# Two PSUM pools made one: scores and transposed scores share three two-bank slots, and one exponential covers a pair of heads

### Which function is being tuned?

```python
def sdpa(q, k, v):
    scores = jnp.einsum('bid,bjd->bij', q, k) * SCALE
    probs = jax.nn.softmax(scores, axis=2)
    return jnp.einsum('bij,bjd->bid', probs, v)

x = attention(ln32(x, ln1_s, ln1_b), ln32(x, ln1_s, ln1_b), Wq1, Wkv1, Wo1, bo1) + x
x = attention(ln32(x, ln2_s, ln2_b), context, Wq2, Wkv2, Wo2, bo2) + x
x = geglu_ff(ln32(x, ln3_s, ln3_b), Wff1, bff1, Wff2, bff2) + x
```

### What does the change do?

PSUM is laid out anew. Three slots of two banks (banks 0 to 5) are turned through by scores, transposed scores and the products of the later stages; bank 6 (`SMALL`) holds only `QM` and `TO`; bank 7 is `PV`. A pair of heads' transposed scores now fills the two banks of one slot, and one exponential reads both (1024 columns), where two of 512 columns stood. `QM` of the next step is placed right behind the weighing in the third quarter. The matmuls are the same in number and shape.

```diff
-        ST_BANKS, PV, SLOT_BANKS = (4, 5, 7), 6, 2
+        PV, SLOT_BANKS, RINGS, SMALL, ALONE = 7, 2, 3, 3, -1
...
-            quarters = [s_units(k + 1, (2, 3) if k == 0 else (3,)), s_units(k + 2, (0,)), [], s_units(k + 2, (2,))]
-            if k + 1 < STEPS:
-                quarters[2].append(("QM", k + 1))
-            quarters[2] += s_units(k + 2, (1,))
-            if k >= 1:
-                quarters[2].append(("TO", k - 1))
-            return quarters
+            return [s_units(k + 1, (2, 3) if k == 0 else (3,)), s_units(k + 2, (0,)), s_units(k + 2, (1,)), s_units(k + 2, (2,))]
...
-        SCHEDULE = [(u, 0 if u[0] in UNRINGED else 4) for u in SETUP] + [(u, 2) for u in LEAVING]
+        SCHEDULE = [(u, 0 if u[0] in UNRINGED else 4) for u in SETUP] + [(u, ALONE if u[0] == "QM" else RINGS) for u in LEAVING]
         for k in range(STEPS):
             for i in range(4):
-                SCHEDULE.append((("step", k, i), 0))
-                own, first = step_units(k)[i], int((k, i) in OWN_FIRST)
-                SCHEDULE += [(u, 0 if u[0] in UNRINGED else 2) for u in own[:first] + EXTRA.get((k, i), []) + own[first:]]
+                if i == 2 and k >= 1:
+                    SCHEDULE.append((("out", k - 1), 0))
+                SCHEDULE += [(("ST", k, i), RINGS), (("W", k, i), 0)]
+                if i == 2 and k + 1 < STEPS:
+                    SCHEDULE.append((("QM", k + 1), ALONE))
+                SCHEDULE += [(u, 0 if u[0] in UNRINGED else RINGS) for u in step_units(k)[i] + EXTRA.get((k, i), [])]
+                if i == 2 and k >= 1:
+                    SCHEDULE.append((("TO", k - 1), ALONE))
...
             if slots:
-                s = turn_of % slots
-                turn_of = s + 1
+                s = SMALL if slots == ALONE else turn_of % slots
+                turn_of = turn_of if slots == ALONE else s + 1
...
-            def transposed(k, i):
-                n = st_unit(k, i)
-                if n + 1 >= len(ST_BANKS):
-                    eng.wait_ge(exp_done, n + 2 - len(ST_BANKS))
+            def ST(u):
+                _, k, i = u
...
-                        mm_ = eng.matmul(ps[:, ST_BANKS[(n + t) % len(ST_BANKS)], P * kc:P * kc + P], kst[r, p, key:key + P],
-                                         qm[r, k % 2, q, :], start=True, stop=True)
-                mm_.then_inc(st_full, 2)
+                        mm_ = eng.matmul(ps[:, bank(u, t), P * kc:P * kc + P], kst[r, p, key:key + P], qm[r, k % 2, q, :], start=True, stop=True)
+                return mm_
...
-                eng.activation(probs[:, half, HP * t + q, :], ps[:, ST_BANKS[n % len(ST_BANKS)], :], ACT.Exp, scale=unfit[:, 0:1]).then_inc(exp_done, 1)
+                dst = probs[:, half, :, :].rearrange("p (t q) n -> p t q n", q=HP)[:, :, q, :]
+                eng.activation(dst, ps[:, bank(u):bank(u) + 2, :], ACT.Exp, scale=unfit[:, 0:1]).then_inc(slot_of(u), 1)
```

More of the change, by code:

```diff
@@ L154, in build @@
         m_ready, m2_ready = sem("m_ready"), sem("m2_ready")
-        st_full, exp_done, pv_full, out_copied = sem("st_full"), sem("exp_done"), sem("pv_full"), sem("out_copied")
+        pv_full, out_copied = sem("pv_full"), sem("out_copied")
         att_done, att2_done = sem("att_done"), sem("att2_done")
@@ L193, in build @@
                  (7, 1): [("L1K", 1), ("PV2", 0)], (7, 2): [("TO2", 0)], (7, 3): [("TA", 0, 1), ("L1K", 0), ("O", 0, 1)]}
-        OWN_FIRST = [(k, 2) for k in range(STEPS)] + [(GROUPS, 3)]
         AFTER = [("TO", STEPS - 1), ("TA", 1, 0), ("ON", 0, 1), ("O", 1, 0), ("T3", 0), ("L1G",), ("FF", 0, 0), ("G", 0, 0), ("T2", 1), ("H", 0, 0), ("Q2P", 1), ("N", 0, 0),
@@ L205, in build @@
         AFTER += [("LS", 0), ("LE", 0), ("N", 1, FC // 2 - 1), ("Y", 1), ("T4", 1), ("LT", 0), ("LS", 1), ("LV", 0), ("LE", 1), ("LT", 1), ("LQ", 0), ("LV", 1), ("LQ", 1), ("LN", 0), ("LN", 1)]
-        UNRINGED = ("step", "normed", "squares", "ON", "attended", "G", "H", "N", "Y", "LE", "LQ", "LN")
-        SCHEDULE = [(u, 0 if u[0] in UNRINGED else 4) for u in SETUP] + [(u, 2) for u in LEAVING]
+        UNRINGED = ("W", "out", "normed", "squares", "ON", "attended", "G", "H", "N", "Y", "LE", "LQ", "LN")
+        SCHEDULE = [(u, 0 if u[0] in UNRINGED else 4) for u in SETUP] + [(u, ALONE if u[0] == "QM" else RINGS) for u in LEAVING]
         for k in range(STEPS):
             for i in range(4):
-                SCHEDULE.append((("step", k, i), 0))
-                own, first = step_units(k)[i], int((k, i) in OWN_FIRST)
-                SCHEDULE += [(u, 0 if u[0] in UNRINGED else 2) for u in own[:first] + EXTRA.get((k, i), []) + own[first:]]
+                if i == 2 and k >= 1:
[6 more added lines that the diff above has]
+                    SCHEDULE.append((("TO", k - 1), ALONE))
         SCHEDULE += [(("attended",), 0)] + [(u, 0 if u[0] in UNRINGED else 3) for u in AFTER]
@@ L250, in selector @@
             return sel[:, 1 + 4 * (p % HG) + 2 * "qk".index(kind) + "hl".index(half), :]
[L252 to L257, removed]
         def rsqrt(eng, link, v, y_, w, h, scale, e, fused=True):
@@ L492, in QM @@
                 return mm_
-            def transposed(k, i):
-                G = k % GROUPS
+            def ST(u):
+                _, k, i = u
                 if i == 0:
                     emptied(eng, ("QM", k))
-                n = st_unit(k, i)
-                if n + 1 >= len(ST_BANKS):
-                    eng.wait_ge(exp_done, n + 2 - len(ST_BANKS))
-                half, _, q = head_of(i)
-                p = pair_of(G, q)
+                half, q = divmod(i, HP)
+                p = pair_of(k % GROUPS, q)
                 for kc in range(HALF):
@@ L515, in weigh @@
                 if kcs[0] == 0:
-                    eng.wait_ge(exp_done, st_unit(k, HG * (half + 1)))
+                    for q in range(HP):
+                        emptied(eng, ("ST", k, HP * half + q))
                 if half == 0 and kcs[0] == 0:
+                    if k == 0:
+                        eng.wait_ge(slot_free[SMALL], LENT[SMALL])
                     eng.wait_ge(pool_done, CONSTS_SET)
@@ L530, in weigh, with W @@
                     mm_.then_inc(pv_full, 1)
-            def step(k, i):
-                transposed(k, 2 * i)
+            def W(u):
+                _, k, i = u
                 kcs = (2 * (i % 2), 2 * (i % 2) + 1)
@@ L673, in _ @@
             fill = {"T1": T1, "tops": tops, "QP": QP, "KP": KP, "VP": VP, "KS": KS, "QS": QS, "K2P": K2P, "K2S": K2S, "V2": V2,
-                    "L1K": L1K, "L1G": L1G, "L1V": L1V, "S": S_, "QM": QM, "TO": TO, "TA": TA, "O": O, "T2": lambda u: turn(u, 0), "Q2P": Q2P,
+                    "L1K": L1K, "L1G": L1G, "L1V": L1V, "S": S_, "ST": ST, "QM": QM, "TO": TO, "TA": TA, "O": O, "T2": lambda u: turn(u, 0), "Q2P": Q2P,
                     "Q2S": Q2S, "S2": S2, "QM2": QM2, "ST2": ST2, "PV2": PV2, "TO2": TO2, "T3": lambda u: turn(u, 1),
@@ L686, in _ @@
             for u, slots in SCHEDULE:
[L687 to L692, removed]
+                if u[0] == "W":
+                    W(u)
                 elif u == ("attended",):
                     weigh(STEPS - 1, 1, range(HALF))
-                    eng.wait_ge(exp_done, st_unit(STEPS, 0))
+                    emptied(eng, ("TO", STEPS - 2))
                     eng.wait_ge(out_copied, STEPS)
@@ L806, in QM, with ST @@
                 if k >= 2:
-                    eng.wait_ge(st_full, st_unit(k - 1, 0))
+                    filled(eng, ("ST", k - 2, HG - 1))
                 eng.activation(qm[:, k % 2, :, :], ps[:, bank(u), 0:HP * P].rearrange("p (q n) -> p q n", q=HP), ACT.Copy).then_inc(slot_of(u), 1)
[L810 to L814, removed]
+            def ST(u):
+                _, k, i = u
+                half, q = divmod(i, HP)
+                filled(eng, u)
+                if q == 0 and k >= 1:
                     eng.wait_ge(pv_full, 2 * (k - 1) + half + 1)
-                eng.activation(probs[:, half, HP * t + q, :], ps[:, ST_BANKS[n % len(ST_BANKS)], :], ACT.Exp, scale=unfit[:, 0:1]).then_inc(exp_done, 1)
+                dst = probs[:, half, :, :].rearrange("p (t q) n -> p t q n", q=HP)[:, :, q, :]
+                eng.activation(dst, ps[:, bank(u):bank(u) + 2, :], ACT.Exp, scale=unfit[:, 0:1]).then_inc(slot_of(u), 1)
             def out_copy(k):
@@ L823, in out_copy @@
                 eng.activation(outT[:, k % 2, :], ps[:, PV, P * (k % 2):P * (k % 2) + P], ACT.Copy).then_inc(out_copied, 1)
[L825 to L829, removed]
             def turned(u, n):
@@ L893, in LQ @@
                 eng.activation(sq[:, i, :], y[:, i, :], ACT.Square, accum_out=ss1[:, i:i + 1]).then_inc(l_sq, 1)
-            drain = {"T1": T1, "QP": QP, "KP": KP, "K2P": K2P, "Q2P": Q2P, "KS": KS, "K2S": K2S, "QS": QS, "VP": VP, "V2": V2, "QM": QM, "L1G": L1G, "L1V": L1V,
+            drain = {"T1": T1, "QP": QP, "KP": KP, "K2P": K2P, "Q2P": Q2P, "KS": KS, "K2S": K2S, "QS": QS, "VP": VP, "V2": V2, "QM": QM, "ST": ST, "L1G": L1G, "L1V": L1V,
```

(4 more changed lines are left out.)

### What does the profiler show before the change?

How to read it: one execution, slowest core, us unless ns; L and a number is a source line. 1 busy time by engine, 2 the same in 40 slices (tenths; PEclk the granted TensorE clock), 3 DMA queues, 4 the chain that set the end, 5 groups by cost and what they waited for, 6 DMA issues and landing times.

```text
span 166.8 us, 3915 instructions; the slowest of 8 cores (164.5 to 166.8 us)
## 1 busy us (share of the span) xinstructions
PE 141.0 (85%) x1561; PEld 93.5 (56%) x1561; DVE 94.1 (56%) x226; ACT 93.8 (56%) x170; POOL 22.8 (14%) x65
## 2 busy tenths in 40 slices
PE   7937999999889898898989889987879889999740
PEld 2415584237544454555655657764768757899510
DVE  0397431789396688988596671453736147322262
ACT  3424345654789977977775858831823932225331
POOL 8405620000000000000052000007100001000061
PEclk9995699999999999999999999999999999999995
DMA  4899999900000000000000000000000000000001
GB/s 109 232 303 277 267 336 274 275 21 2 0 0 6 0 4 4 0 4 0 4 0 4 0 4 4 0 6 2 0 2 4 0 0 4 0 0 0 0 0 63
DMA packets 6273, 9.22 MB, mean 55 GB/s; under 512 B 752, under 2 KB 5232, under 8 KB 6000
## 3 DMA queue, kind: packets, MB, share of 16 engines
q1 hardware_dynamic: 5696, 8.63, 17.4%
q10 hardware_dynamic: 560, 0.35, 1.0%
HBM read 8.71 MB, written 0.26 MB: 54 GB/s over the span
## 4 chain that ended last, share of the span: by engine, by line
PE 47%; DVE 25%; ACT 9%; issue 6%; DMA 6%; POOL 4%; SPq 1%; DVEq 0%; POOLq 0%; ACTq 0%
PE ps L363 31%; DVE mm L1038 14%; DMA wkv<-in_Wkv 6%; PE ps L645 4%; PE ps L479 3%; ACT probs L817 3%; PE ps L527 2%; DVE klo L1002 1%; PE ps L619 1%; PE ps L508 1%; ACT kst L774 1%; SPq L286 1%; DVE mm L1118 1%; ACT khi L752 1%; DVE m_cols L1031 1%
## 5 line engine op out<-in xcount | busy, mean ns | idle before, releaser
L817 ACT ACTIVATE probs<-ps,unfit 128x512 f32<-128x512 f32 x64 | 40.4, 686 | 10.1 <-PE ps L508 9.6
L1038 DVE TENSOR_REDUCE mm<-ps 128x2 f32<-128x1024 f32 x32 | 38.7, 1220 | 8.8 <-PE ps L479 8.2
L527 PE MATMUL ps<-probs,v 128*32 128x128 f32 x512 | 20.4, 278 | 1.9 <-ACT outT L823 1.7
L363 PE MATMUL ps<-tok,wff 128*128 128x128 f32 x128 | 15.7, 277 | 0.0
L527 PEld LDWEIGHTS ps<-probs,v 128*32 128x32 f32 x512 | 12.2, 109 | 5.8 <-ACT probs L817 3.0
L363 PEld LDWEIGHTS ps<-tok,wff 128*128 128x128 f32 x128 | 15.2, 192 | 0.4
L479 PE MATMUL ps<-kst,qst 64*128 64x512 f16 x64 | 12.1, 386 | 3.3 <-DVE mm L1038 1.9
L262 POOL TENSOR_SCALAR half_var<-mv 128x1 f32<-128x1 f32 (+1 forms) x3 | 0.6, 191 | 93.6 <-DVE mv L936 86.5
L866 ACT ACTIVATE kst<-ps,cols 128x128 f32<-128x128 f32 x16 | 5.0, 363 | 14.0 <-PE ps L363 14.0
L508 PE MATMUL ps<-qm,kst 64*128 64x128 f16 x256 | 12.5, 217 | 0.2 <-ACT probs L817 0.2
L681 PE MATMUL ps<-ones_b 128*128 128x512 bf16 x35 | 11.1, 464 | 1.2 <-POOL ones_b L317 1.2
(11 more groups left out here) (194 smaller groups left out, 242.8 us busy)
## 6 DMA issues: line engine op xcount, KB each, us to landing
wff<-in_Wff SPq DMA_DIRECT2D x1, 2048.0 KB, 14.7
x<-in_x SPq DMA_DIRECT2D x4, 256.0 KB, 6.9
wkv<-in_Wkv SPq DMA_DIRECT2D x2, 512.0 KB, 10.1
wff<-in_Wff SPq DMA_DIRECT2D x1, 1024.0 KB, 17.1
rows<-in_rows SPq DMA_DIRECT2D x1, 640.0 KB, 12.0
sel<-in_sel SPq DMA_DIRECT2D x1, 544.0 KB, 10.7
wo<-in_Wo SPq DMA_DIRECT2D x2, 256.0 KB, 10.0
wq<-in_Wq ACTq DMA_DIRECT2D x1, 256.0 KB, 7.0
```

The lines of the kernel that those rows point to most:

```text
L363: mm_ = eng.matmul(out, lhs, rhs, start=(i == 0), stop=(i == len(terms) - 1))
L527: mm_ = eng.matmul(ps[VPAD * h:VPAD * h + VPAD, PV, P * (k % 2):P * (k % 2) + P], v1[:, key, HG * G + h, :], probs[:, half, h, P * kc:P * ...
L817: eng.activation(probs[:, half, HP * t + q, :], ps[:, ST_BANKS[n % len(ST_BANKS)], :], ACT.Exp, scale=unfit[:, 0:1]).then_inc(exp_done, 1)
L1038: eng.tensor_reduce(mm[:, k % 2, blk, q, :], ps[:, bank(u):bank(u) + 2, :], AX.X, ALU.max).then_inc(slot_of(u), 1)
```

### How long did it take before?

| | before |
|---|---|
| time, median of 3 | 169.57 us (168.93 to 169.78) |
| span of the profiled execution (core 4) | 166.8 us |
| spans of its eight cores | 164.5 to 166.8 us |
| PE busy | 141.0 us (85%) |
| VectorE busy | 94.1 us (56%) |
| ScalarE busy | 93.8 us (56%) |
| chain that ended last | PE 47%, DVE 25%, ACT 9%, issue 6%, DMA 6%, POOL 4% |
| attention steps | about 50 to 110 us of the span |

### Faster or slower?

Change in run time: +0.73%.

The kernel became slower, by less than 1%: 171.46 us against 169.78 us (medians of 21 executions each), and the ratio of the two is 1.0073 with a 95% interval of 1.0042 to 1.0103, that is 1.24 us more (0.7 to 1.7). The medians hold some executions in which one die ran at a lower clock; the ratio leaves them out.

What follows compares the result with a forecast made beforehand. No engine was held full; two slots, too few in the third quarter, put reduction and refill in series. Gains of 2.4 us over eight steps and 0.4 us from exponentials took 169.57 to about 166.8 us, range 164.5 to 170.2.

Steps and rivals of the forecast that it cites:

- nothing is added on TensorE: On TensorE, across the steps: the change was said to add no work, so no cost was counted.
- the bank for the small products: Third quarter of a step: small products leave the shared slots, so every refill waits for the third slot back, not the second.
- The gain of a step: Each of eight steps, 6.48 us without extra work: up to 0.49 us less, 0.3 taken, 2.4 us over all eight.
- VectorE's idle 0.49 us: One wait of VectorE per step for scores, ahead of a reduction; without it VectorE needs about 5.99 us.
- the first loop: Third quarter, two slots shared with small products: reduction, refill and reduction in series, with VectorE idle 0.49 us.
- The exponential's price: ScalarE: one exponential of 1024 columns takes about 1.11 us, against 1.37 us for a pair of narrow ones.
- 32 pairs free some 8 us: ScalarE, over 32 pairs of exponentials: the wide instruction saves some 8 us, most of it off the path.
- 0.4 us of the whole: Saving from wide exponentials counted on the path, through the earlier copy of weighted values and crowded steps 5 to 7.
- The way to the other side: Transposed scores without own banks wait in TensorE's queue, feeding ScalarE later: 0.3 us per step, 172.0 us; slower: chance 0.19.

### Why was the prediction wrong?

The prediction was 166.8 us, faster by 2.8; measured was a loss of 0.73% (1.24 us). It saw the change as new slots and a wider exponential, took the list of the work as given, and put the cost on TensorE at nothing.

**The main cause: the change also reorders the list that all engines walk.** The scores of a quarter of a step were put ahead of its extra work, where they had stood behind it. VectorE takes the list in order, so a reduction of 1.23 us came ahead of work that TensorE was about to need: TensorE then waited 0.72 us for the normalised rows and 0.52 us for a low half of the queries. With the old order put back in the changed kernel, and nothing else, the stretch from the end of the set-up to the end of the feed-forward took 118.14 instead of 119.91 us (118.95 in the kernel before), and the kernel ran at 0.9920 of the time before instead of 1.0073. With the old order in only the two quarters that hold these two waits the stretch took 118.81 us. With the new order given to the kernel before, and nothing else, it took 122.14 instead of 118.95 us and ran at 1.0181. That the order costs is shown both ways; that it does so through VectorE is read from the two waits, since the list orders the other engines' work too. The prediction had no term for this; "nothing is added on TensorE" was true of its matmuls and false of its waits.

**The second cause: a bank of its own is not free at the start.** The prediction counted the bank for the small products as pure gain. But the set-up still turns through all eight banks, and its last value projection sits in the slot that holds the small bank. The first small product waited 0.69 us for its copy. With that product alone put back among the shared slots, the wait was gone; with both causes undone the stretch took 117.28 us, 1.67 less than before, and the kernel ran at 0.9859 of the time before (0.9835 to 0.9883). So the slots and the wide exponential, as changed, are a gain once the two losses are gone: 1.67 us in this stretch, about 0.2 us for each of the eight steps, where 2.8 were forecast. The whole time says 2.4 us (1.41% of 169.78), but some 0.7 of it lies outside the stretch and is not explained.

**The gain of a step was also wrong.** The prediction said that a step without extra work can lose up to 0.49 us, took 0.3 of it, and gave the same to all eight steps. It named VectorE's idle 0.49 us as the bound. That wait fell to 0.17 us, but a step fell only from 6.47 to 6.31 us. With the changed slots and the two narrow exponentials kept it took 6.47 us. A second loop of the same length can be read in the timeline of ScalarE before (core 4):

```profile
66.07 3.81 ACT L817 ACTIVATE probs<-ps,unfit 128x512 f32<-128x512 f32 x6 [0.84 <-PE ps L508]
69.78 0.28 ACT L823 ACTIVATE outT<-ps 128x128 f32<-128x128 f32 x1
69.93 1.28 ACT L817 ACTIVATE probs<-ps,unfit 128x512 f32<-128x512 f32 x2
71.32 0.38 ACT L808 ACTIVATE qm<-ps 128x256 f16<-128x256 f32 x1
72.54 3.81 ACT L817 ACTIVATE probs<-ps,unfit 128x512 f32<-128x512 f32 x6 [0.84 <-PE ps L508]
```

ScalarE works from 66.07 to 71.70 us without a pause that the rows show, through the exponentials, the copy of the weighted values and the copy of the small product, and then waits 0.84 us for the next transposed scores. The prediction worked out what VectorE and TensorE need in a step, and not this. Three slots opened the first loop, and only the wide exponential shortened the step, by 3.79 - 3.64 = 0.15 us up to the copy of the weighted values. That the step has these two loops is a reading of the timelines; that the slots alone gave it nothing is measured. And only three of the eight steps are plain, without extra work; the crowded ones have chains of their own.

**The exponential's price was right, its saving was not.** 1.11 us for 1024 columns was forecast and 1.113 measured. But "32 pairs free some 8 us" took a pair of narrow ones at twice the mean of 0.686 us, and two of them in a row overlap and take 1.26 to 1.28 us. The busy time of all exponentials fell from 40.4 to 35.6 us, by 4.8. The prediction gave 0.4 us of the whole to it, in the crowded steps 5 to 7. Taking the wide exponential away from the changed kernel cost 1.16 us in the stretch, of which 0.03 fell in steps 5 and 6 and 0.17 behind them, step 7 included; the whole time did not rise with it (1.0065 against 1.0073), so what it is worth there is not shown.

**The way to the other side was named wrongly.** It was to be the transposed scores, which lost their own banks and must wait in TensorE's queue for a reduction. Such waits are there but small: with the narrow exponentials in the changed slots it was 0.20 us in each of the three plain steps; in the changed kernel TensorE's loading of weights for these products idled 1.9 us in all until a reduction was done. They did not make the steps longer than before: the plain ones got quicker, and with the old order the crowded ones too, the stretch that held the two waits from 9.95 to 9.45 us. That a loss came at all had been given a chance of 0.19, for another reason than the one that held.

What stays open: the stretch from the end of the set-up to the last sum of the feed-forward explains 0.96 us of the 1.24, which lies within the interval. The ratios of most of the other kernels lie below what their stretches give, by up to 0.6% (the kernel with the first product moved: +0.67 us by its stretch, 0.9983 by its ratio). That part lies ahead of the stretch, behind it, or in executions unlike the profiled one. In the profiled execution of the kernel before, the work behind the stretch took 8.61 us on core 1 and 9.28 us on core 6. On the latter the granted clock fell from 1.00 to 0.50 (from 2.4 to 1.2 GHz) in the microsecond from 156, after one in which TensorE was busy throughout; on the former it fell only in that from 162, after one in which TensorE did nothing. Up to the end of the span, with the store of the result, the two differ by less: 11.26 and 11.45 us. So early a fall, within 3.4 us of the end of the stretch, came on five of the eight cores of the kernel before, on four of the changed one and on none with the old order put back, in one execution each. Whether the change shifts how often this falls on the slowest core was not tested.

### What carries over to other kernels?

Where all engines walk one list, a rewrite that changes the banks must be compared with the old list unit by unit: an engine that is 44% idle still hands things over late if a long instruction is put ahead of a short one that another engine awaits. A bank set aside for a later stage inherits the last user of the stage before, so look at who held it last. And when a wait is to be removed, look for the other loops of the same length: here the new slots alone gave nothing in a step without extra work, where a second loop looks as long as the one they opened.

### What did the runs show of the hardware?

The normalisation of 256 columns on VectorE, 0.41 us in the kernel before and after, took 0.97 us in one of its four places, on each of the eight cores, in the kernel with the first small product moved, and again in the kernel before with the new order. The timelines of VectorE and GpSimd in the first of these (core 3), with the rows of the changed kernel (core 1) behind them:

```profile
116.12 0.97 DVE L921 TENSOR_SCALAR tok_ln<-xs,mv,rstd 128x256 f32<-128x256 f32 x1 [2.26 <-POOLq L335]
```

```profile
116.22 0.72 POOL L337 TENSOR_TENSOR res<-xs,rows 128x256 f32<-128x256 f32 x1 [0.18 <-POOL rstd L257]
```

```profile
116.29 0.41 DVE L921 TENSOR_SCALAR tok_ln<-xs,mv,rstd 128x256 f32<-128x256 f32 x1 [2.26 <-POOLq L335]
```

```profile
116.40 0.89 POOL L337 TENSOR_TENSOR res<-xs,rows 128x256 f32<-128x256 f32 x1 [0.19 <-POOL rstd L257]
```

Both wait for the end of GpSimd's chain of small instructions and begin 0.1 us apart. Either VectorE takes 0.97 us and GpSimd 0.72, or VectorE takes 0.41 and GpSimd 0.89: one of the two is held, by 0.56 or by 0.17 us, and never both. No edit touches either instruction. The Trainium skill, "SBUF — State Buffer", section "SBUF: two separate sides", says that VectorE, in some of its modes, and GpSimd take a shared pair of ports as an exclusive lock, so that whoever comes first keeps it for its whole instruction and the other stops. That one of the two is held agrees with it. The row of VectorE starts first in both cases, so the rows do not show who came first to the ports, and VectorE, when held, ends 0.15 us behind GpSimd, less than its own 0.41. The ports themselves were not tested by a run. The stretch that holds this instruction, from ScalarE's last copy of a small product (`QM`) to the third sum with the residual, took 18.93 us there and 18.36 in the changed kernel. So a step this close to a tie can hide most of a real gain, here 0.57 of the 0.68 us won at the start.
